# Graph attention on one core: the first block gathers rows of x and multiplies them itself, and gathers run up to 14 groups ahead

### What does this kernel compute?

```python
sent = nodes[senders] @ Ws + Ws_b
e_att = sent + edges @ We + We_b
recv = nodes[receivers] @ Wr + Wr_b
logits = mish(e_att + recv) @ attn_w + attn_b          # per head
w = softmax of logits over the edges of one receiver
out = segment_sum(w * e_att, receivers)
x = layernorm(x + out)
```

### Which lines change?

Window 0 gathers rows of x instead of rows of the source table, so it needs no table; TensorE turns the gathered rows, ScalarE copies them, and TensorE multiplies them by the source weights into the group's sum. The biases of source and edges are added to the receivers' rows of that window. Gathers may run 14 groups ahead of the products instead of 4. The receivers' products are staged in the space of turned x as it is used up, not in the landing buffers, and the second load of edges and of source indices is issued earlier.

```diff
-AHEAD = 4
+AHEAD = 14
...
-        xT_all = sb("xT_all", [P, J, GN])
+        xT_flat = sb("xT_flat", [P, J * D])
+        xT_all = xT_flat[:, J * (D - GN):J * D].rearrange("p (j n) -> p j n", n=GN)
...
+        senderT = sb("senderT", [P, 2, GT, P])
...
-        xr_stage = flat_late[0:GN, 0:J * D].rearrange("p (j d) -> p j d", d=D)
+        xr_stage = xT_flat[0:GN, :].rearrange("p (j d) -> p j d", d=D)
...
+            load_senders(1, S - M)
...
             for a, z in XR_STORES:
                 sp.wait_ge(s_xs, NB + -(-z // GT))
                 store_columns(xr_dram, xr_stage, a, z, s_xrtable)
+            load_edges(1, S - M)
             sp.wait_ge(s_xrtable, 16 * 2 * len(XR_STORES))
             sp.wait_ge(s_base, 2)
-            load_edges(1, S - M)
-            load_senders(1, S - M)
...
+            pool.wait_ge(src_landed[0], 16)
+            gathers(0, 0, x)
             pool.wait_ge(s_table, 16 * 2 * len(TABLE_STORES))
-            pool.wait_ge(src_landed[0], 16)
-            gathers(0, 0)
-            pool.wait_ge(s_search, SEARCH)
-            pool.wait_ge(s_xrtable, 16 * 2 * len(XR_STORES))
             pool.wait_ge(src_landed[1], 16)
-            gathers(1, 1)
+            gathers(1, 1, xs_dram)
...
+            def turn_senders(g):
+
+                a, n = GROUPS[g]
+                if g == 0:
+                    pe.wait_ge(s_first_xr, 1)
+                pe.wait_ge(gath_landed[0][g], 16 * n)
+                wait(pe, senderT_ready, g)
+                for j in range(n):
+                    tr = nc.tensor.transpose(ps_senderT[:, j, :], gath[0][:, a + j, :], ident[:, :])
+                tr.then_inc(senderT_ps, 1)
+
+            def first_products(g):
+
+                n = GROUPS[g][1]
+                q = g % 2
+                pe.wait_ge(edgeT_ready, g + 1)
+                pe.wait_ge(onehotT_ready, g + 1)
+                pe.wait_ge(senderT_ready, g + 1)
+                wait(pe, z_ready, g - 1)
+                if g == 0:
+                    pe.wait_ge(s_first_xr, 2)
+                for j in range(n):
+                    nc.tensor.matmul(ps_z[q][:, j, :], edgeT[:, q, j, :], we_sb[:, :], start=True, stop=False)
+                    nc.tensor.matmul(ps_z[q][:, j, :], senderT[:, q, j, :], ws_sb[:, :], start=False, stop=False)
+                    mm = nc.tensor.matmul(ps_z[q][:, j, :], onehotT[:, q, j, :], xr_buf[:, 0, :],
+                                          start=False, stop=True)
+                mm.then_inc(z_ps, 1)
...
             pe.wait_ge(s_xs, 2 * NB)
-            turn(0, 0, 0, 0)
-            turn(0, 0, 0, 1)
+            for g in range(2):
+                turn(0, 0, 0, g)
+                turn_senders(g)
...
+            def copy_senderT(g):
+                n = GROUPS[g][1]
+                q = g % 2
+                act.wait_ge(senderT_ps, g + 1)
+                wait(act, z_ps, g - 1)
+                nc.scalar.copy(senderT[:, q, 0:n, :], ps_senderT[:, 0:n, :]).then_inc(senderT_ready, 1)
...
+            nc.vector.tensor_tensor(xr_buf[:, 0, :], xr_buf[:, 0, :], bias_s[:, :], ALU.add).then_inc(s_first_xr, 1)
...
+                if not there(w - 1):
+                    nc.vector.tensor_copy(Zv[:, b, a:a + n, 0:D], ps_z[g % 2][:, 0:n, :]).then_inc(z_ready, 1)
+                    return
                 dve.wait_ge(gath_landed[b][g], k * (16 * n) + 16 * n)
```

More of the change, by code:

```diff
@@ L76, in gat_kernel @@
     assert N == J * GN and E == GN * EP and W % 2 == 1 and W > 6 and N > 2 * P
-    assert J * D + EP - 1 <= 2 * T * D
+    assert T * ZC + EP - 1 <= J * D and J * D + EP <= 2 * T * ZC
     assert X_LOADS[-1][1] == J and TABLE_STORES[-1][1] == J and XR_STORES[-1][1] == J
@@ L80, in gat_kernel @@
     NB = len(BATCHES)
+    assert all((a + n) * D <= J * (D - GN) + (a + n) * GN for a, n in BATCHES[:-1])
     ctx = ExitStack()
@@ L148, in gat_kernel @@
         wr_sb = sb("wr_sb", [P, D])
-        bias_in = sb("bias_in", [GN, 2, D])
-        bias_s = sb("bias_s", [GN, D])
+        bias_in = sb("bias_in", [P, 2, D])
+        bias_s = sb("bias_s", [P, D])
         bias_r = sb("bias_r", [P, D])
@@ L180, in gat_kernel @@
         x_all = flatZ[0:GN, 0:J * D].rearrange("p (j d) -> p j d", d=D)
-        flat_late = landing[:, 1:3, :, :].rearrange("p b t d -> p (b t d)")
-        xr_stage = flat_late[0:GN, 0:J * D].rearrange("p (j d) -> p j d", d=D)
+        xr_stage = xT_flat[0:GN, :].rearrange("p (j d) -> p j d", d=D)
         dst_all = flatZ[0:GN, J * D:J * D + EP].bitcast(I32)
@@ L185, in gat_kernel @@
         xs_stage = flatOH[0:GN, 0:J * D].rearrange("p (j d) -> p j d", d=D)
-        fall = flat_late[0:GN, 2 * T * D - (EP - 1):2 * T * D]
+        fall = flatZ[0:GN, T * ZC:T * ZC + EP - 1]
         def ps(name, shape):
@@ L196, in gat_kernel @@
         ps_sum = ps("ps_sum", [P, 512])
+        ps_senderT = ps_sum[:, :].rearrange("p (t n) -> p t n", n=P)
         ps_dve = ps("ps_dve", [P, 512])
@@ L226, in gat_kernel @@
         s_first_xr = sem("s_first_xr")
+        senderT_ps = sem("senderT_ps")
+        senderT_ready = sem("senderT_ready")
         s_xrtable = sem("s_xrtable")
@@ L635, in _ @@
             sp.sem_inc(stored, 17)
-            one_row = lambda v: v.rearrange("(o h) d -> o (h d)", o=1).to_broadcast([GN, D])
+            one_row = lambda v: v.rearrange("(o h) d -> o (h d)", o=1).to_broadcast([P, D])
             sp.dma_start(ws_sb[:, :], ws_k.rearrange("f h d -> f (h d)")).then_inc(s_const, 16)
@@ L710, in _, with gathers @@
             nc.gpsimd.iota(iota_pi[:, :], pattern=[[0, 1]], base=0, channel_multiplier=1).then_inc(s_pool, 1)
-            def gathers(w, b):
+            def gathers(w, b, table):
                 for g, (a, n) in enumerate(GROUPS):
@@ L718, in gathers @@
                         nc.gpsimd.indirect_dma_start(
-                            gath[b][:, t, :], None, xs_dram,
+                            gath[b][:, t, :], None, table,
                             bass.IndirectOffsetOnAxis(ap=src_i[:, b, t:t + 1], axis=0))\
                             .then_inc(gath_landed[b][g], 16)
+            pool.wait_ge(src_landed[0], 16)
+            gathers(0, 0, x)
             pool.wait_ge(s_table, 16 * 2 * len(TABLE_STORES))
-            pool.wait_ge(src_landed[0], 16)
-            gathers(0, 0)
-            pool.wait_ge(s_search, SEARCH)
-            pool.wait_ge(s_xrtable, 16 * 2 * len(XR_STORES))
             pool.wait_ge(src_landed[1], 16)
-            gathers(1, 1)
+            gathers(1, 1, xs_dram)
             with pool.Fori(1, W // 2) as i:
@@ L732, in _ @@
                     pool.wait_ge(src_landed[b], i * 16 + 16)
-                    gathers(i * 2 + b, b)
+                    gathers(i * 2 + b, b, xs_dram)
             pool.wait_ge(src_landed[0], (W // 2) * 16 + 16)
-            gathers(W - 1, 0)
+            gathers(W - 1, 0, xs_dram)
             general(pool, general_pool)
@@ L801, in turn @@
                 tr.then_inc(onehotT_ps, 1)
+            def turn_senders(g):
[22 more added lines that the diff above has]
+                mm.then_inc(z_ps, 1)
             def products(w, b, k, g):
+                if not there(w - 1):
+                    first_products(g)
+                    return
                 a, n = GROUPS[g]
@@ L810, in products @@
                 if g == 0:
[L811 to L814, removed]
+                    pe.wait_ge(xr_landed[b], k * 16 + (16 if b else 0))
                 for j in range(n):
@@ L852, in window @@
                         turn(w1, b1, k if w1 is w else (k + b if b else k), g1)
+                    if not there(w - 1) and there(w) and g + 2 < NG:
+                        turn_senders(g + 2)
                     for m in SUM_LAST.get(g, []) if there(w - 2) else []:
@@ L969, in window @@
                         copy_onehotT(w1, b1, g1)
+                    if not there(w - 1) and here and g + 2 < NG:
+                        copy_senderT(g + 2)
                     if here:
@@ L987, in _ @@
                 copy_onehotT(0, 0, g)
+                copy_senderT(g)
             run(act, window)
@@ L1055, in _ @@
             nc.vector.tensor_tensor(xr_buf[:, 0, :], ps_sum[:, 0:D], bias_r[:, :], ALU.add).then_inc(s_first_xr, 1)
+            dve.wait_ge(s_first_xr, 1)
+            nc.vector.tensor_tensor(xr_buf[:, 0, :], xr_buf[:, 0, :], bias_s[:, :], ALU.add).then_inc(s_first_xr, 1)
             dve.wait_ge(s_later, 16 * NLATER)
```

### What did one profiled run look like?

How to read it: one execution, slowest core, us unless ns; L and a number is a source line. 1 busy time by engine, 2 the same in 40 slices (tenths; PEclk the granted TensorE clock), 3 DMA queues, 4 the chain that set the end, 5 groups by cost and what they waited for, 6 DMA issues and landing times.

```text
span 2637.4 us, 45852 instructions
## 1 busy us (share of the span) xinstructions
PE 1939.2 (74%) x13621; PEld 1793.7 (68%) x13621; DVE 1887.9 (72%) x3941; ACT 1924.1 (73%) x3126; POOL 1545.1 (59%) x1640
## 2 busy tenths in 40 slices
PE   5677777777777777777777777776777777777776
PEld 5667666676666666666776776676766766766665
DVE  2667767777777677677777777777767767776767
ACT  1777777777777787777777778777777777777775
POOL 2566656566665665666566565656656656665661
PEclk8788888878888897888888878878878888888887
DMA  6422322232322232232232232232232233232220
GB/s 193 130 77 80 112 81 78 81 112 79 103 90 78 80 114 78 78 114 78 81 112 79 79 112 78 79 105 87 79 100 93 79 94 98 79 115 77 78 81 18
DMA packets 106714, 240.18 MB, mean 91 GB/s; under 512 B 45800, under 2 KB 72546, under 8 KB 99658
## 3 DMA queue, kind: packets, MB, share of 16 engines
q0 software_dynamic: 52224, 107.06, 15.0%
q1 hardware_dynamic: 53334, 132.54, 14.6%
q10 hardware_dynamic: 1128, 0.25, 0.0%
HBM read 229.98 MB, written 9.74 MB: 91 GB/s over the span
## 4 chain that ended last, share of the span: by engine, by line
DVE 43%; another core or an unknown queue 21%; issue 16%; PE 11%; ACT 6%; DVEq 1%; DMA 1%; SPq 0%; ACTq 0%
DVE Z L1125 8%; DVE tbuf L1142 7%; DVE tbuf L1133 7%; DVE Z L1209 7%; DVE onehot L1116 5%; PE ps_sum L828 4%; DVE logit L1148 3%; PE ps_z L816 2%; PE ps_z L817 2%; ACT tbuf L931 1%; ACT tbuf L934 1%; PE ps_z L755 1%; ACT tbuf L924 1%; PE ps_edgeT L794 1%
## 5 line engine op out<-in xcount | busy, mean ns | idle before, releaser
L718 POOL DMA_INDIRECT landing<-xs_table,src_i x1632 | 1544.1, 946 | 1041.9 <-issue 444.6
L816 PE MATMUL ps_z<-we_sb,edgeT 128*128 128x128 f32 x3264 | 763.8, 318 | 96.9 <-issue 95.8
L817 PE MATMUL ps_z<-xr_buf,onehotT 128*128 128x128 f32 x3264 | 748.6, 314 | 86.4 <-issue 86.4
L828 PE MATMUL ps_sum<-Z,onehot 128*128 128x132 f32 x3264 | 556.6, 321 | 207.5 <-issue 82.4
L816 PEld LDWEIGHTS ps_z<-we_sb,edgeT 128*128 128x128 f32 x3264 | 608.4, 230 | 115.7 <-issue 113.1
L817 PEld LDWEIGHTS ps_z<-xr_buf,onehotT 128*128 128x128 f32 x3264 | 604.4, 229 | 108.5 <-issue 107.9
L828 PEld LDWEIGHTS ps_sum<-Z,onehot 128*128 128x128 f32 x3264 | 483.7, 224 | 232.6 <-issue 151.9
L1116 DVE TENSOR_TENSOR onehot<-iota_f,ps_dve 128x512 f32<-128x512 f32 x408 | 275.7, 676 | 373.8 <-remote 293.4
L924 ACT ACTIVATE tbuf<-Z,c_zmax 128x512 f32<-128x512 f32 x408 | 296.0, 726 | 173.6 <-DVE Z L1125 99.8
L908 ACT COPY edgeT<-ps_edgeT 128x512 f32<-128x512 f32 x408 | 238.2, 584 | 183.2 <-remote 137.3
L794 PE MATMUL ps_edgeT<-ident,landing 128*128 128x128 f32 x1632 | 291.3, 304 | 109.0 <-ACT edgeT L908 58.6
(11 more groups left out here) (113 smaller groups left out, 1046.7 us busy)
## 6 DMA issues: line engine op xcount, KB each, us to landing
landing<-in_edge_attr_dram SPq DMA_DIRECT2D x51, 2048.0 KB
landing<-xs_table,src_i POOLq DMA_INDIRECT x1632
x_in<-in_x_dram SPq DMA_DIRECT2D x51, 64.0 KB
xr_in<-xr_table SPq DMA_DIRECT2D x51, 64.0 KB
out_dram<-y_out SPq DMA_DIRECT2D x51, 64.0 KB
xr_buf<-xr_table SPq DMA_DIRECT2D x50, 64.0 KB
xs_table<-onehot SPq DMA_DIRECT2D x2, 896.0 KB
xr_table<-landing SPq DMA_DIRECT2D x1, 1568.0 KB
```

The source lines that it names most:

```text
L718: nc.gpsimd.indirect_dma_start(gath[b][:, t, :], None, xs_dram, bass.IndirectOffsetOnAxis(ap=src_i[:, b, t:t + 1], axis=0))\
L816: nc.tensor.matmul(ps_z[q][:, j, :], edgeT[:, q, j, :], we_sb[:, :], start=True, stop=False)
L817: mm = nc.tensor.matmul(ps_z[q][:, j, :], onehotT[:, q, j, :], xr_buf[:, b, :], start=False, stop=True)
L828: mm = nc.tensor.matmul(ps_sum[:, 0:ZC], OHv[:, b, t, :], Zv[:, b, t, :], start=(t == 0), stop=(t == T - 1))
```

### What were the times without the change?

| what | value |
|---|---|
| median time | 2636.82 us (2620.75 to 2637.79, 3 runs) |
| time of the profiled execution | 2639.26 us |
| its span | 2637.4 us |
| granted TensorE clock, mean | 0.836 of full speed |
| busy: PE, PEld, DVE, ACT, POOL | 1939.2, 1793.7, 1887.9, 1924.1, 1545.1 us |
| additions of gathered rows (L1125) | start from 75.8 to 2600.0 us, 408 of them |
| moved by DMA | 240.18 MB, mean 91 GB/s |

### What did the forecast say?

The prediction took gathers starving TensorE's instruction supply, relieved by the limit on the lead, to hold the pace. It summed 2637 + 9 + 24 - 12 = 2658 us and predicted 2655 us, 8 in 10 between 2585 and 2725.

### What happened to the run time?

The edit cost 4.9% of the run time.

| kernel | median, us | runs |
|---|---|---|
| before | 2627.75 (2615.89 to 2637.79) | 10 |
| changed | 2757.42 (2744.52 to 2760.03) | 10 |

The ratio is 1.0487, with a 95% interval of 1.0462 to 1.0512: the change makes the kernel about 130 us slower. The profiled execution's span went from 2637.4 to 2755.9 us, 118.5 us more.

What follows compares the result with a forecast made beforehand.

Steps and rivals of the forecast that it cites:

- in the windows the lead limit still paces GpSimd, only ten groups further ahead: In the windows, the limit on the lead keeps setting GpSimd's pace, ten groups further ahead; no term in the sum.
- source indices queued behind 2 MB of edges: In the windows, source indices may gate GpSimd once per window and lump its pauses, costing more; no size given.
- the prediction's way to a faster kernel: In the windows, deeper lead breaks lockstep of starvation and pause, half a microsecond per two groups, about 2550 us; over 1% faster 0.25.
- a later first window: At the start, batches starved during the turning of x make the first window an estimated 9 us later.
- window 0 with its extra products: In window 0, eight more matmuls' worth of instructions per group and 0.58 us of copying cost about 24 us with starvation.
- The gain at the end: At the end, the last 14 groups instead of 4 run free of gathers, ten times 1.2 us, giving back 12 us.
- The wait for the table: At the start, the first gathers' wait is removed, but the receivers' products ended the start, at 68 us; no gain counted.
- a starved instruction supply: Inside bursts, gathers starve TensorE of instructions: 1.78 us of "issue" ahead of a matmul, until GpSimd pauses 2.59 us.

### Why the prediction missed the size

The measured time is 2757.42 us against 2627.75 before, 4.9% slower. Predicted were 2655 us, with a range up to 2725 and a chance of 0.38 for slower.

**The main cause.** While GpSimd issues gathers without a pause, the signals of finished work on TensorE reach the other engines late, up to 30 us at the start, and a lead of 14 groups lets more of them run without a break: at the start 56 (32 and, once the table is stored, 24) that nothing paces, and, in the windows, 12 or 16 in a row (28 such runs) where the source indices come late (33 waits for them). With the lead set back to 4 and all else of the change kept, the kernel took 2624.24 us, 1.0003 times the kernel before; so the whole of the loss hangs on the lead of 14. By the additions of gathered rows, one per group, the profiled span grew by 40.9 us up to the first group, shrank by 1.0 us in window 0, and grew by 78.9 us in windows 1 to 50: 95.6 us more in all but the last 14 steps, 16.7 us less in these.

**The step that failed: "in the windows the lead limit still paces GpSimd, only ten groups further ahead".** It was priced at nothing, and it cost 95.6 us, 0.248 us on each of 385 groups (the last 14 groups, which run free of gathers, left out). The prediction named the reason, source indices queued behind 2 MB of edges that lump GpSimd's pauses, and gave it no number. In the trace GpSimd waited 171.3 us for indices between 200 and 2550 us, a wait that the kernel before does not have. With indices asked for ahead of the edges, at the same lead of 14, this wait was gone, the step of these 385 groups fell from 6.471 to 6.228 us (6.222 before), and the time to 2668.48 us. A lead of 10, which asks for the indices four groups later, also had no such wait and a step of 6.213 us. So it is the wait for the indices and not the distance. Nor did the deeper lead break the rhythm of bursts and pauses, the prediction's way to a faster kernel: without the wait the step is what it was.

How the wait turns into a loss is argued here, not shown by a run. GpSimd's pauses of over 1 us added up to 10.8 us per window before and 12.8 us after (windows 4 to 47), and 2.0 us more in each of 48 windows make up the 95.6 us. A reading that fits is that a lump costs more than the same pauses apart: at one such place GpSimd waited 5.27 us for indices while TensorE's signals were prompt anyway, and then issued 12 gathers in a row; a turning of edges that ran at 1373.18 us was copied at 1383.63, sums done at 1377.93 were seen at 1383.88, both only when GpSimd paused again, and VectorE had stood for 6.89 us. That reading is not the whole of it: of the 44 windows, the 28 whose first gathers stood in such a long run had 13.2 us of pauses, but the other 16 had 12.0. And the place in the queue behind the edges is only a part of the delay: there SyncE asked for the indices 6.0 us after the edges, and they were in use 4.3 us after that. Asking ahead of the edges changes both, so the runs do not say which of the two counts.

That there would be a wait, though not its price, could have been seen ahead of the run. In the kernel before, SyncE asks for edges, receivers' rows and receiver indices one after the other at the start of a window, and for source indices only once the gathers that used their buffer have landed; with a lead of 14 these have landed long before, so the source indices are asked for right behind the others. A lead of 14 asks for the first gather of the window after next when the third group's products are done. The trace after bears out how near the two moments are: the median ask for the indices comes 11.8 us after the first addition of a window, the third addition 12.2 us after it. With 4.3 us from the ask to the first gather, a wait was to be expected and not just possible.

**The start: right about the gathers, wrong in its parts.** The prediction had 9 us for a later first window and 24 us for window 0 with its extra products; measured were 40.9 and -1.0 us. The sum, 33 against 39.9, was near by luck. The source products ended at 61.4 us (30.1 before), because signals came so late (a turning done at 15.70 us was copied at 45.92) that the chain of turning, copy and product all but stopped until 46 us, where the prediction, with batches 4.26 us apart in the kernel before, put 9 us. The receivers' products were then held by the 24 gathers of window 1, from 67.3 to 107.4 us. Window 0 itself got away free: those gathers were done by then, and eight groups took 46.2 us (47.2 before) in spite of four more products and turnings in each. That it is the gathers and not the bytes was shown with the 32 gathers replaced by plain DMAs of the same size from SyncE's queue: the source products ended at 27.6 us, and the first group came at 61.9 us instead of 116.7.

**The gain at the end: about right.** Twelve microseconds were forecast for gathers that end ten groups earlier. The last 14 steps took 81.5 us in the kernel before and 64.8 in the changed one, 16.7 less. With the rest of the change kept they took 77.1 us at a lead of 4, 73.7 at 10, and 68.7 at 14 with the indices early, so the gain goes with the lead; each is one trace.

**What the rest of the change is worth.** At a lead of 4 the first group came at 72.1 us instead of 75.8, and the addition that opens window 1 at 116.1 instead of 123.0, some 7 us that the timed runs do not resolve. The wait for the table that the change removes did not end the start before; the receivers' products did, at 68 us, as the prediction said.

**The mechanism: gathers yes, a starved instruction supply not for the long waits.** The prediction read TensorE's idle time as a lack of instructions. The trace shows another thing for the long waits of VectorE and ScalarE: the instructions had run, and their signals were late. The copy at 45.92 us waits for nothing but the turning that ran at 15.70, and the trace has that signal's arrival at 45.89. Such waits appear as "remote" in the profile: between 200 and 2550 us VectorE had 579.4 us of them after the change (513.6 before) and ScalarE 404.1 us (263.8 before).

**What stays open.** Where the signals are held, no trace or run here shows. Beside late signals, TensorE itself also goes on in single instructions with "issue" ahead of them, matmuls about 1.4 us apart (1380.63 and 1382.06 us). Such idle time is what the prediction had read, and between 200 and 2550 us it grew too, from 364.9 to 436.7 us; whether it follows from the held signals or is a second effect was not tested. The Trainium skill says on the page "Runtime: NRT & Kernel Launch", section "Instruction fetch mechanics", that instructions are fetched in blocks of 16 KiB through a DMA queue of the engine's own, mostly hidden; the profile of the changed kernel agrees that fetching is rare, 14 packets and 0.23 MB in one instruction queue, 15 packets and 0.12 MB in the other, for 2755.9 us.

### What carries over to other kernels?

A limit on how far a producer may run ahead can be doing a second job, here that of giving another engine its turns; before raising it, look at what happens while the producer pauses, and whether the deeper lead asks for its inputs (here the indices) before they are loaded. Work moved into an idle stretch at the start is free only if it does not hold up the engine that ends that stretch. A clock made of one instruction per unit of work, split into start, step and end, tells such losses apart at once, and changing one order of loads is a cheap test of a cause.

### What did the runs show of the hardware?

Gathers issued by GpSimd in an unbroken run, 1.25 us apart, delay the signals of TensorE. At the start of the changed kernel they stay prompt for the first 8 gathers, some 10 us (a copy at 12.43 us still follows its turning at once); in the windows the delay begins sooner (in the kernel before, work done after five gathers of a run was seen 5.2 us late). Then they are held, up to 30 us at the start. Some come through during a run (the addition at 36.82 us, 21 us late); the rest arrive together some 1.7 to 3.4 us after the last gather of a run is issued (1339.6 and 1341.3 us in the kernel before, 42.6 and 45.9 in the changed one). In a window of the changed kernel a copy and a one-hot that waited for two different pieces of TensorE's work, done 4 us apart, were released within 0.25 us of each other (1383.63 and 1383.88). The same 2 MB by plain DMAs from SyncE's queue, in the same stretch of the start, did nothing of the kind (source products done at 27.6 us instead of 61.4, in one run).

The Trainium skill, page "SBUF — State Buffer", section "SBUF: two separate sides", says that the engines' ports and those of the DMAs cannot contend and that TensorE never waits for anyone there. The trace does not contradict this: the matmuls themselves run at their usual length, and what is late are their signals. A batch takes 1.04 us where the granted clock was 1.00, the level of 2.4 GHz (21 to 24 us in the kernel before, 54 to 57 in the changed one), and 2.07 us where it was 0.50, the level of 1.2 GHz (57 to 62 and 46 to 49 us, behind 2.89 and 22.30 us in which TensorE had stood).
